# A graph layer by Strassen-like products: x loaded step by step, masks formed earlier, one subtraction moved to GpSimd

### What does this kernel compute?

```python
h = jnp.maximum(_layernorm(x, axis=-1), 0.0)        # x: 8192 x 256, f32
mask = (adj > 0).astype(x.dtype)                    # adj: 8192 x 8192, int32
deg = jnp.sum(mask, axis=1, keepdims=True)
agg = mask @ h / jnp.maximum(deg, 1.0)
self_f = h @ W_self + b_self
nb_f = agg @ W_nb + b_nb
combined = jnp.concatenate([self_f, nb_f], axis=-1)
out = x + jax.nn.relu(combined @ W_comb + b_comb)
```

### Which lines change?

Five things change. The first 14 pairs of x are loaded at the start, and each later one after the store of an earlier pair; before, all of x and half step 0 of adj were issued at the start. The blocks of half step 0 are loaded at pairs 12 to 18, those of half step 1 at pairs 21 to 26, and two of half step 2 at pairs 28 and 29. The masks of half step 0 are formed a few pairs earlier, and VectorE forms its two masks of half step 1 before the first stage ends. GpSimd takes the low halves of the corners from VectorE. The first sums are read (by ScalarE and VectorE) ahead of the masks of half step 3 and the third part of half step 2.

```diff
-FORM_STEPS_S = {22: A12, 24: A21}
-FORM_STEPS_V = {26: A22, 28: A11}
+FORM_STEPS_S = {20: A12, 22: A21}
+FORM_STEPS_V = {23: A22, 25: A11}
+TURN_STEPS_V = {24: A22, 26: A11}
 TURN_STEPS = {30: (A12, A21)}
 DIFFERENCE_STEP = 31
+NEXT_STEPS_V = {27: A22, 28: A11}
+X_AHEAD = 14
+LOAD_STEPS = {12: A12, 14: A21, 16: A22, 18: A11}
+NEXT_LOADS = {21: (1, A12), 23: (1, A21), 24: (1, A22), 26: (1, A11), 28: (2, A22), 29: (2, A11)}
...
-            for j in range(4, LATE):
-                load_x(j)
-            for j in range(PAIRS - 2, PAIRS):
+            for j in range(4, X_AHEAD):
                 load_x(j)
-            load_step(0)
 
             sp.wait_ge(c_ready, 1)
             sp.wait_ge(w_product, 2)
-            for j in range(LATE, PAIRS - 2):
-                load_x(j)
             for j in range(PAIRS):
                 store_own(j)
-                for b in [b for steps in (FORM_STEPS_S, FORM_STEPS_V) for at, b in steps.items() if at + 1 == j]:
-                    load_block(1, b)
+                if j + X_AHEAD < PAIRS:
+                    load_x(j + X_AHEAD)
+                if j in LOAD_STEPS:
+                    load_block(0, LOAD_STEPS[j])
+                if j in NEXT_LOADS:
+                    load_block(*NEXT_LOADS[j])
...
-            load_step(2)
             load_again(0)
+            load_block(2, A12)
+            load_block(2, A21)
             load_step(3)
...
+            def low_of_corners(j):
+                pool.wait_ge(t_high, 2 * j + 1)
+                pool.tensor_tensor(t16[:, j, M2:M2 + 2, P:D], corners(j), t16[:, j, M2:M2 + 2, 0:P], ALU.subtract
+                                   ).then_inc(corner_low, 1)
...
-            for j in range(PAIRS + 1):
-                if j >= 1:
+            for j in range(PAIRS + 2):
+                if 1 <= j <= PAIRS:
                     combine(j - 1)
+                if j >= 2:
+                    low_of_corners(j - 2)
...
                     act.wait_ge(combined, j - RING + 1)
-                    act.wait_ge(t_low, 2 * (j - RING) + 1)
+                    act.wait_ge(corner_low, j - RING + 1)
...
-            for i in range(1, 4):
-                form_both(i)
+            form_both(1)
+            form_both(2)
             for r in range(PAIRS):
                 copy_low_a(r)
+                if r == 0:
+                    form_both(3)
                 copy_low_b(r)
...
             def low_of_t(j):
-                dve.wait_ge(t_high, 2 * j + 1)
-                dve.tensor_tensor(t16[:, j, M2:M2 + 2, P:D], corners(j), t16[:, j, M2:M2 + 2, 0:P],
-                                  ALU.subtract).then_inc(t_low, 1)
                 dve.wait_ge(t_high, 2 * j + 2)
...
+                if j >= 3:
+                    low_of_t(j - 3)
                 if j in FORM_STEPS_V:
                     form(0, FORM_STEPS_V[j])
-                    turn_own(0, FORM_STEPS_V[j])
+                if j in TURN_STEPS_V:
+                    turn_own(0, TURN_STEPS_V[j])
+                if j in NEXT_STEPS_V:
+                    form(1, NEXT_STEPS_V[j])
...
-                if j >= 3:
-                    low_of_t(j - 3)
...
-            for i in range(1, 3):
-                make_first(i)
-                make_second(i)
-                make_third(i)
+            dve.wait_ge(corner_low, PAIRS)
+            make_second(1)
+            make_third(1)
+            make_first(2)
+            make_second(2)
             for r in range(PAIRS):
                 i = 2 * r + 3
                 merge_a(r)
                 outer_sums(r)
+                if r == 0:
+                    make_third(2)
```

More of the change, by code:

```diff
@@ L204, in graph_layer @@
         t_low = sem("t_low")
+        corner_low = sem("corner_low")
         formed_v = sem("formed_v")
@@ L228, in x_tile, with corners @@
             return x_pair(j)[:, t * D:(t + 1) * D]
+        def corners(j):
+            return kept[:, j % RING, :, :].rearrange("p t (c m) -> p (t c) m", c=4)[:, 2:8:5, :]
         @block.sync
@@ L333, in combine @@
                 if j >= RING:
-                    pool.wait_ge(t_low, 2 * (j - RING + 1))
+                    pool.wait_ge(t_low, j - RING + 1)
                 pool.tensor_tensor(c[:, 0:2, :].rearrange("p f m -> p (f m)"), z[:, 0, :], z[:, 1, :], ALU.add)
@@ L382, in evict @@
                     act.wait_ge(combined, j - RING + 1)
-                    act.wait_ge(t_low, 2 * (j - RING) + 1)
+                    act.wait_ge(corner_low, j - RING + 1)
                 act.activation(kept[:, j % RING, :, :], pair_ps[j % RING][:, :, :], ACT.Copy, scale=Z_SCALE).then_inc(evicted, 1)
-            def corners(j):
-                return kept[:, j % RING, :, :].rearrange("p t (c m) -> p (t c) m", c=4)[:, 2:8:5, :]
             def high_of_t(j):
@@ L528, in product @@
                 if i == 0 and n == M4:
-                    pe.wait_ge(t_low, 2 * KQ)
+                    pe.wait_ge(t_low, KQ)
+                    pe.wait_ge(corner_low, KQ)
                     pe.wait_ge(ones_set, 2 * len(ONES_OF))
@@ L532, in product @@
                     pe.wait_ge(ones_set, 5 * len(ONES_OF))
-                    pe.wait_ge(t_low, 2 * PAIRS)
+                    pe.wait_ge(t_low, PAIRS)
+                    pe.wait_ge(corner_low, PAIRS)
                 width = D + 1 if n in ONES_OF else D
@@ L591, in form @@
                 dve.wait_ge(stage_full[b], (i + 1) * DONE)
+                if i >= 1:
+                    dve.wait_ge(turned_v, 2 * (i - 1) + 1 + (b == A11))
                 dve.tensor_scalar(mask[:, b, :], stage[:, b, :], 0.0, float(MINUS_ONE_BYTE),
@@ L604, in turn_other @@
                 dve.wait_ge(formed_s, 2 * i + 1 + (b == A21))
+                if i >= 1:
+                    dve.wait_ge(operand_ready, 3 * (i - 1) + 2)
                 dve.transpose(turned[:, b - A12, :], mask[:, b, :].bitcast(U32)).then_inc(turned_s, 1)
```

### What does the profiler show before the change?

How to read it: one execution, slowest core, us unless ns; L and a number is a source line. 1 busy time by engine, 2 the same in 40 slices (tenths; PEclk the granted TensorE clock), 3 DMA queues, 4 the chain that set the end, 5 groups by cost and what they waited for, 6 DMA issues and landing times.

```text
span 937.3 us, 18648 instructions
## 1 busy us (share of the span) xinstructions
PE 898.5 (96%) x7704; PEld 756.5 (81%) x7704; DVE 769.4 (82%) x1316; ACT 389.8 (42%) x391; POOL 98.3 (10%) x164
## 2 busy tenths in 40 slices
PE   7599997899999999999999999999999999999997
PEld 4254456788888888888888888888888888888886
DVE  6499897888888888888888888888888888888883
ACT  5488964333333333333333333333333333333320
POOL 4498870000000000000000000000000000000000
PEclk9899999899999999999999999999999999999999
DMA  9822358999999999999999999999999999999950
GB/s 327 317 80 79 113 208 320 394 392 385 384 371 374 376 371 380 387 386 366 380 371 377 364 377 379 365 367 386 377 356 379 371 376 379 371 376 374 388 215 12
DMA packets 65460, 312.78 MB, mean 334 GB/s; under 512 B 6880, under 2 KB 16224, under 8 KB 32608
## 3 DMA queue, kind: packets, MB, share of 16 engines
q1 hardware_dynamic: 65376, 311.59, 84.2%
HBM read 294.78 MB, written 16.78 MB: 332 GB/s over the span
## 4 chain that ended last, share of the span: by engine, by line
PE 82%; DVE 9%; DMA 4%; ACT 3%; issue 2%; POOL 1%; SPq 0%; POOLq 0%; ACTq 0%; DVEq 0%
PE banks L538 82%; DMA stage<-in_adj_dram 2%; DMA out_dram<-operands 2%; DVE t L581 2%; DVE xh L568 2%; DVE few L554 2%; DVE t L562 1%; ACT mask L400 1%; DVE t L578 1%; PE banks L493 1%; DVE few L557 0%; DMA t<-in_L_gnn_W_comb_dram 0%; ACT operands L384 0%; ACT t L394 0%; DVE mask L592 0%
## 5 line engine op out<-in xcount | busy, mean ns | idle before, releaser
L538 PE MATMUL banks<-t,operands 128*128 128x257 f16 x7168 | 788.9, 273 | 9.5 <-DVE work L642 8.8
L538 PEld LDWEIGHTS banks<-t,operands 128*128 128x128 fp8e4 x7168 | 699.2, 98 | 99.3 <-issue 9.0
L400 ACT ACTIVATE mask<-stage,few 128x2048 fp8e4<-128x2048 int32 x128 | 252.6, 1999 | 301.4 <-DVE turned L605 253.8
L592 DVE TENSOR_SCALAR mask<-stage 128x2048 uint8<-128x2048 int32 x128 | 154.1, 1225 | 5.8 <-DMA stage<-in_adj_dram 5.8
L642 DVE TENSOR_TENSOR work<-banks,work 128x512 f32<-128x512 f32 x32 | 22.1, 692 | 113.1 <-ACT work L439 113.1
L484 PE MATMUL banks<-t,xh 128*128 128x512 f16 x384 | 90.0, 384 | 0.7 <-DVE xh L568 0.7
L619 DVE TENSOR_TENSOR operands<-turned,operands 128x1024 uint32<-128x1024 uint32 x64 | 78.4, 1225 | 8.8 <-DVE turned L605 0.5
L601 DVE STREAM_TRANSPOSE operands<-mask 128x512 uint32<-128x512 uint32 x128 | 83.1, 687 | 0.1
L605 DVE STREAM_TRANSPOSE turned<-mask 128x512 uint32<-128x512 uint32 x128 | 81.9, 678 | 0.0
L621 DVE TENSOR_TENSOR operands<-turned,operands 128x1024 uint32<-128x1024 uint32 x64 | 78.5, 1226 | 0.0
L484 PEld LDWEIGHTS banks<-t,xh 128*128 128x128 f16 x384 | 37.6, 98 | 41.6 <-issue 2.2
(11 more groups left out here) (50 smaller groups left out, 363.9 us busy)
## 6 DMA issues: line engine op xcount, KB each, us to landing
stage<-in_adj_dram SPq DMA_DIRECT2D x256, 1024.0 KB, 7.9
out_dram<-operands SPq DMA_DIRECT2D x32, 256.0 KB, 2.4
xh<-in_x_dram SPq DMA_DIRECT2D x32, 256.0 KB, 9.2
own<-out_dram SPq DMA_DIRECT2D x32, 256.0 KB, 10.1
out_dram<-xh SPq DMA_DIRECT2D x32, 256.0 KB, 4.0
t<-in_x_dram SPq DMA_DIRECT2D x30, 256.0 KB, 7.6
t<-in_L_gnn_W_comb_dram SPq DMA_DIRECT2D x2, 256.0 KB, 4.8
turned<-in_x_dram SPq DMA_DIRECT2D x2, 256.0 KB, 9.9
```

The lines of the kernel that those rows point to most:

```text
L400: act.activation(mask[:, b, :].bitcast(FP8), stage[:, b, :], ACT.Sigmoid, bias=steep, scale=STEEP, saturate=False).then_inc(formed_s, 1)
L538: mm = pe.matmul(banks[:, n, 0:width], bytes_of[:, c, :, s], t16[:, KQ * h + SUB * c + s, n, 0:width], start=(h == 0 and c == 0 and s == 0 ...
L592: dve.tensor_scalar(mask[:, b, :], stage[:, b, :], 0.0, float(MINUS_ONE_BYTE), ALU.is_gt, ALU.mult).then_inc(formed_v, 1)
```

### What were the times without the change?

| | before |
|---|---|
| median of 3 runs | 941.41 us (941.06 to 942.09) |
| profiled execution, its own time | 939.12 us |
| its span in the trace | 937.3 us |
| TensorE (PE) busy | 898.5 us (96%) |
| VectorE (DVE) busy | 769.4 us (82%) |
| ScalarE (ACT) busy | 389.8 us (42%) |
| GpSimd (POOL) busy | 98.3 us (10%) |
| DMA, all queues | 312.78 MB, mean 334 GB/s |

### What happened to the run time?

Run time went down by 1.3%.

The changed kernel took 929.26 us (median of 4 runs, 926.71 to 929.87) against 941.47 us before (median of 4 runs, 941.06 to 942.09): a ratio of 0.9865, 95% interval 0.9845 to 0.9884. The profiled execution took 926.71 us, the fastest of the four, with a span of 924.9 us. The profiled execution of the kernel before was faster than its median too, by 2.35 us, so the two traces can be set against each other.

A forecast was written before the change was run, and what follows sets the result against it. Changes act only in the making of h, where GpSimd, then VectorE in the last ten pairs, limits a pair, and the first three half steps; later TensorE is nearly full. 941.4 - 11 + 8 - 1 - 9 = 928 us, range 917 to 939.

The forecast's parts named there:

- The early stall: First stage: ScalarE's 12.72 us wait for a store behind x and the first masks goes; about 11 us come back.
- GpSimd becomes the limit of a pair: Making of h: with the subtraction GpSimd takes about 3.8 us a pair; 0.45 us lost on some 18 pairs, 8 us.
- In the last ten pairs VectorE limits: Last ten pairs, with masks: VectorE's saving of some 3 us is mostly eaten by two masks; 1 us gained in the sum.
- net loss for the pace: Pace of the pairs: 8 us lost with GpSimd as the limit, 1 us gained in the last ten pairs.
- The way to slower: GpSimd and VectorE slow each other, 4.6 us a pair: 32 us against 21 gained, some 952 us; slower by over 0.2%: 0.09.
- The stall after the second half step: Product: of TensorE's 8.78 us idle, about 8 go with the copy ahead of the mask and earlier third half step loads.
- the seam before: Product, at the seam before the stall after the second half step: 1 us more gained.

### Why was the prediction right?

The forecast was 928 us, the measured time 929.26 us. **The main cause of the gain is that two waits at the seams of the stages went: an early wait of ScalarE for a place in the ring of evicted pairs, whose store was late, worth 10.3 us, and a stall of TensorE after the second half step, worth 7.0 us; moving the corners' subtraction to GpSimd gave 9.7 us back.** Each number is what undoing that part alone, on top of the changed kernel, did to the time. In the traces the sum is 13.0 us gained by pair 3, 9.7 us of them lost again up to the products (by the move and the masks together), and 9.1 us gained in the products; the forecast had 11, 7 and 9. The mechanisms of the two gains were right; that the loss came out near its forecast has luck in it, as the third step below shows.

- *The early stall, forecast at 11 us.* Right. The own store stood behind all of x and the first blocks of adj in one queue, and ScalarE idled 12.72 us for it. With 14 pairs loaded first, the eviction of pair 3 starts at 27.20 us instead of 40.23. With all the loads of x and of half step 0 put back to the start the kernel took 939.56 us, and the eviction idled 14.27 us. The Trainium skill (DMA: Bandwidth & Descriptors, "Queues, rings and completion order") says that on each DMA engine descriptors are consumed in ring order; the trace agrees, with a store issued at 23.69 us, behind all those loads, for which ScalarE waited until 40.23 us.
- *GpSimd becomes the limit of a pair, forecast at 8 us lost in some 18 pairs.* The mechanism was right, the spread over the stage was not. From 50 to 75 us GpSimd's busy time went from 21.46 to 24.52 us of 25, and VectorE's fell from 24.76 to 18.56. But the subtraction costs GpSimd 0.665 us, not the 0.88 us taken from a sum of 256 elements, and the pace went from 3.41 to 3.65 us a pair: 0.24 us, 2.8 us over the twelve pairs from 7 to 19, not 0.45 us each. (The forecast's own terms, 3.05 and 0.88 us, make 3.93 us a pair, not the 3.8 us that it went on with.) Most of it is lost once in four pairs, when GpSimd also computes the reciprocal roots for four pairs at once (1.84 us). The Trainium skill (GPSIMD Engine Reference, "Engine selection") has GpSimd some 2 times slower at operations with two inputs; for this subtraction the rows have 665 against 434 ns, 1.5 times.
- *In the last ten pairs VectorE limits, and taking the corners from it saves some 3 us there, of which the masks leave 1.* This step failed. The stretch from pair 19 to the first product took 40.39 us before and 46.04 us after, 5.7 us more instead of 1 us less. GpSimd was the fuller engine there, not VectorE: 14.92 against 14.02 us of 15 from 100 to 115 us. With the corners back on VectorE the stretch took 41.65 us, although VectorE formed the same masks and was busy all of those 15 us. So the move alone cost 4.4 us there: some 1.8 us at pair 20, where such roots and ScalarE's first mask follow each other, and 2.8 us at pair 30, where VectorE waited 3.29 us for the block of its second mask of half step 1 and TensorE 3.27 us behind it; with the corners on VectorE that wait was not there. The forecast's net loss for the pace, 7 us (8 less 1), came close to the 9.7 us of the medians and the 6.9 us of the traced spans only because two sizes were off in opposite directions: 2.8 us for 8 in the pairs before the masks, a loss of 4.4 us for a gain of 1 in the last ones. That is luck.
- *The way to slower, GpSimd and VectorE holding each other up, with GpSimd at 4.6 us a pair and 952 us in all,* did not come: the pace was 3.65 us a pair on the mean before the masks, and GpSimd's three sums took no longer on the mean than before (2.24 us a pair from 50 to 100 us, 2.30 us before). The Trainium skill (Perfetto Trace Analysis, "Optimizing Scalar/DVE Operations") warns that GpSimd and VectorE share a read port, so that moving work between the two might not help. The move did not help, it cost 9.7 us; but the means of the sums show nothing of a shared port, and no run here separates the port from the work that GpSimd got.
- *The stall after the second half step, forecast at 8 us less, by the copy ahead of the mask and the earlier loads together.* Right together: idle in the products fell from 9.5 to 2.1 us (the 0.76 us at the seam before is among what went), and the busy time of the matmuls by 1.7 us. Apart, each is nearly enough: with the mask put back ahead of the copy the kernel took 931.09 us, with the blocks of half step 2 loaded late again 930.73 us, with both 936.27 us and an idle of 7.56 us. The chain was: block lands, ScalarE makes the mask and then copies the sums, the next product starts. With the copy in front, late loads do little harm; with early loads, the masks are made in time. What is left of it, 2.13 us two half steps later, is the same chain.
- *What stays open.* The three undone parts add up to 929.26 + 10.3 + 7.0 - 9.7 = 936.9 us, 4.3 us short of the 941.2 us of before. The rest, masks of half steps 0 and 1 made earlier among them, was not taken apart, and parts need not add up where one hides another. Nor is it shown how much of the 9.7 us came through TensorE's granted clock, which was 0.93 from 50 to 100 us with the move and 1.00 without it. One try to move a mask later, out of its wait for its block, cost 3.7 us, because the load that waits for that mask held up two stores behind it.

### What carries over to other kernels?

Where one queue issues everything in program order, what stands ahead of a store that frees a buffer, be it bytes (12.72 us here) or a load that waits for another engine (3.7 us), is on the path of whoever needs that buffer. Before work is moved from a full engine to a "mostly idle" one, read the second engine's busy time in that stage and not over the span: GpSimd was busy for 10% of the span but for 91% (22.80 of 25 us) of a stretch of its stage, and the kernel without that move is 9.7 us faster. A stall at the end of a chain of three can have several cures that do not add up (undoing one cost 1.8 us, the other 1.5 us, both 7.0 us); undo them singly and together before giving one the credit.

### What did the runs show of the hardware that was not expected?

A stall of TensorE can cost more than its idle time, because the matmuls behind it may run at half the clock. Busy times and granted clock (after the five engines' times) behind the 8.78 us of idle in the kernel before, by stretches of some 2 us:

```profile
159.00:168.00 9.00, 0.22 (x4) 0.03 (x2) 6.95 (x11) 4.93 (x5) 0.00 (x0) 0.79 1.00 422
168.00:170.00 2.00, 2.00 (x10) 1.42 (x11) 1.97 (x6) 0.00 (x0) 0.00 (x0) 0.50 1.08 438
170.00:172.00 2.00, 2.00 (x15) 1.54 (x14) 1.97 (x5) 0.00 (x0) 0.00 (x0) 0.72 1.00 420
172.00:174.00 2.00, 2.00 (x20) 1.76 (x19) 2.00 (x4) 0.00 (x0) 0.00 (x0) 1.00 1.03 434
```

and behind the 3.58 us of idle when only the masks were put back ahead of the copy:

```profile
159.00:161.00 2.00, 1.92 (x10) 1.37 (x11) 1.93 (x6) 0.00 (x0) 0.00 (x0) 0.50 0.97 391
161.00:163.00 2.00, 2.00 (x11) 1.42 (x10) 1.97 (x5) 0.00 (x0) 0.00 (x0) 0.50 1.08 449
163.00:165.00 2.00, 2.00 (x11) 1.40 (x10) 2.00 (x4) 0.00 (x0) 0.00 (x0) 0.50 1.00 422
165.00:167.00 2.00, 2.00 (x20) 1.73 (x18) 1.75 (x5) 0.00 (x0) 0.00 (x0) 0.99 1.05 438
```

At 0.50 (1.2 GHz of 2.4) 10 or 11 matmuls pass in 2 us instead of 20, so the shorter idle was followed by the longer slow stretch: in the traced executions the products were busy 790.1 us in that run, 788.9 us before and 787.2 us after the change. The length of the idle alone does not decide it. After the 2.13 us that the changed kernel has, the clock stayed at 1.00. In the run with only the blocks of half step 2 loaded late again it fell to 0.50 after 2.31 us of idle, though TensorE had been busy without a break for 24.75 us before, and stayed at 1.00 after 2.96 us two half steps later. So one trace need not speak for all: the other three executions of the changed kernel were 2.2 to 3.2 us longer than the traced one, at a mean granted clock of 0.993 or 0.994 instead of 0.995, and no trace shows which stretch slowed there.
